# Score products over all 128 rows of a head group, queries zero in the other heads' rows, and 56 products on zeros

**Profile.** How to read it: one execution, slowest core, us unless ns; L and a number is a source line. 1 busy time by engine, 2 the same in 40 slices (tenths; PEclk the granted TensorE clock), 3 DMA queues, 4 the chain that set the end, 5 groups by cost and what they waited for, 6 DMA issues and landing times.

```text
span 213.7 us, 3675 instructions; the slowest of 8 cores (209.0 to 213.7 us)
## 1 busy us (share of the span) xinstructions
PE 195.1 (91%) x1216; PEld 135.0 (63%) x1216; DVE 115.9 (54%) x436; ACT 92.0 (43%) x215; POOL 51.2 (24%) x84
## 2 busy tenths in 40 slices
PE   7489958998999999999999999999999998579994
PEld 2158745534656666655465765577678766469993
DVE  6913886999536344328543965567123303466554
ACT  0934894002433332415431464347757756113320
POOL 8940328999200000000001012112122203110000
PEclk9956999755555555555556655599999999658999
DMA  5399034530020000000000000000000000000000
GB/s 146 107 268 316 6 107 144 161 85 4 1 50 5 0 0 3 2 0 0 5 0 1 0 3 2 2 2 3 2 3 0 3 2 0 0 28 0 2 3 25
DMA packets 6691, 7.95 MB, mean 37 GB/s; under 512 B 784, under 2 KB 6032, under 8 KB 6288
## 3 DMA queue, kind: packets, MB, share of 16 engines
q1 hardware_dynamic: 6384, 6.88, 10.6%
q10 hardware_dynamic: 288, 0.83, 1.4%
HBM read 4.50 MB, written 0.26 MB: 22 GB/s over the span
## 4 chain that ended last, share of the span: by engine, by line
PE 82%; ACT 9%; DVE 3%; issue 3%; DMA 2%; DVEq 0%; ACTq 0%
PE ps L1145 17%; PE ps L1113 14%; PE ps L1234 13%; PE ps L1171 13%; PE ps L1256 7%; PE ps L1155 6%; DMA xs<-x 2%; ACT kop L906 2%; ACT w_head L956 2%; PE ps L1049 2%; PE ps L1181 1%; PE ps L1050 1%; DVE unread L724 1%; PE ps L1056 1%; PE ps L1211 1%
## 5 line engine op out<-in xcount | busy, mean ns | idle before, releaser
L724 DVE CUSTOM_DVE_ANT_0 unread<-ps,hidden_s 128x512 bf16<-128x512 f32 (+1 forms) x96 | 53.9, 597 | 41.6 <-PE ps L1113 41.5
L969 ACT ACTIVATE probs<-ps 128x448 f32<-128x448 f32 (+2 forms) x96 | 45.9, 492 | 47.1 <-PE ps L1155 37.5
L1145 PE MATMUL ps<-qop,kop 32*128 32x256 f32 (+1 forms) x192 | 48.3, 388 | 0.5 <-ACT probs L969 0.5
L1145 PEld LDWEIGHTS ps<-qop,kop 32*128 32x128 f32 x192 | 36.2, 259 | 15.7 <-issue 6.4
L1113 PE MATMUL ps<-kop,qop 32*128 32x512 f32 (+1 forms) x96 | 41.3, 648 | 1.8 <-DVE rowmax L724 1.6
L1171 PE MATMUL ps<-probs,vop 128*32 128x256 f32 (+3 forms) x384 | 28.8, 443 | 0.0
L1113 PEld LDWEIGHTS ps<-kop,qop 32*128 32x128 f32 x96 | 17.5, 258 | 11.9 <-DVE rowmax L724 7.9
L611 POOL TENSOR_TENSOR hid<-shared 128x256 f32<-128x256 f32 x16 | 11.7, 730 | 54.9 <-DVE shared L863 54.9
L1234 PE MATMUL ps<-h_head,w_head 128*128 128x256 f32 x64 | 22.0, 344 | 0.1
L1171 PEld LDWEIGHTS ps<-probs,vop 128*32 128x32 f32 x384 | 12.9, 140 | 11.2 <-issue 7.2
L1234 PE MATMUL ps<-h_head,w_rest 128*128 128x256 f32 x64 | 19.6, 307 | 0.0
(11 more groups left out here) (128 smaller groups left out, 244.4 us busy)
## 6 DMA issues: line engine op xcount, KB each, us to landing
w_s<-w SPq DMA_DIRECT2D x3, 1024.0 KB, 10.4
kop<-kparts SPq DMA_DIRECT2D x12, 128.0 KB, 2.1
qop<-qparts SPq DMA_DIRECT2D x12, 64.0 KB, 1.9
xs<-x SPq DMA_DIRECT2D x4, 128.0 KB, 4.1
hidden_s<-later_params ACTq DMA_DIRECT2D x1, 484.0 KB, 3.9
mix_s<-mix_params ACTq DMA_DIRECT2D x1, 323.5 KB, 4.3
yo<-y SPq DMA_DIRECT2D x4, 64.0 KB, 2.1
xyo<-xy SPq DMA_DIRECT2D x4, 64.0 KB, 2.1
```

Of the source, the lines that this page charges most:

```text
L724: v.tensor_tensor_reduce(out=unread[n % 2][:, 0:end - at], in0=max_b[n % MAX_BANKS][:, 0:end - at], in1=hidden[:, SEQ - W * (t + 1) + at:S ...
L969: a.activation(probs_of(m)[:, i, 0:WIDTH[m]], exp_b[e % EXP_BANKS][:, 0:WIDTH[m]], ACT.Exp, scale=SCALE)\
L1145: last = t_.matmul(exp_b[e % EXP_BANKS][:, at:at + w], head_rows(kop, g, i, slice(jj * P, (jj + 1) * P)), head_rows(qop, g, i, slice(h * H ...
```

**Starting point.**

| | before |
|---|---|
| median of 3 runs | 216.51 us |
| profiled execution, its time | 215.48 us |
| its span on the slowest core | 213.7 us |
| PE (TensorE matmul) busy | 195.1 us, 91% |
| DVE (VectorE) busy | 115.9 us, 54% |
| ACT (ScalarE) busy | 92.0 us, 43% |
| POOL (GpSimd) busy | 51.2 us, 24% |
| PEclk, 40 slices of 5.3 us | 9956999755555555555555655599999999658999 |
| PE's share of the chain that ended last | 82% |

**Reference program.**

```python
h = layernorm(x)
x = x + ((sum(exp(-q*q/2) * exp(-k*k/2), axis=head)) * v) @ Wo + bo   # first block
h = layernorm(x, ln1)
q, k, v = (h @ w).reshape(b, t, 16, 8)           # 16 heads of 8, 4 x 1024 tokens
scores = where(causal, q @ k.T, -inf)            # per head
ctx = softmax(scores / sqrt(8)) @ v
x = x + ctx @ wo + bo
h = layernorm(x, ln2)
x = x + top-2-of-8 experts of h: (silu(h @ w1[e]) * (h @ w2[e])) @ w3[e]
```

**Change tried.**

- `scores` and `exponents` take all 128 rows of a head group. The query operand has four column sets instead of one (`SHARE = 4`), one for each head, with zeros in the rows of the other three heads; the keys operand is as before. The products' columns and counts stay.
- The query projection makes each query in four rows at once (weights widened from 128 to 512 columns, `by_part`), so its product, ScalarE's copy and VectorE's subtraction are four times as wide; the query rows are then placed by four DMAs per chunk. GpSimd clears the wider operand in four pieces.
- The row maxima are laid out on a diagonal of a wider tile and turned with two transposes instead of one.
- Units `qk`, `heads`, `rests` and `rows` are split into one for the queries and one for the keys. PSUM banks of the first stages are reassigned, and some tiles (the residual's, the early experts' hidden) now share memory with others, with the waits that this needs.
- `FILLED` goes from 0.0 to 0.8: 56 products on zeros (128x512, bf16) are put into gaps before the experts. The scheduler's estimates of the changed units are changed too, so its orders differ.

```diff
-FILLED = 0.0
+FILLED = 0.8
+SHARE = 4
+HEAD_ORDER = sorted(range(HG), key=lambda i: (i % SHARE, i // SHARE))
...
+    for n in range(4):
+        pool("zero_queries", n, 0.95 * SHARE / 2)
...
-        pe("qk", c, 0.65, ("turned1", c), *if_(c, ("rests", c - 1)))
-        pe("v", c, 0.43, ("turned1", c), ("qk", c), *if_(c, ("v_out", c - 1)))
-        act("heads", c, 0.45, ("qk", c))
+        pe("q", c, 0.85, ("turned1", c), *if_(c, ("q_rests", c - 1)))
+        pe("k", c, 0.43, ("turned1", c), ("q", c), *if_(c, ("k_rests", c - 1)))
+        pe("v", c, 0.43, ("turned1", c), ("k", c), *if_(c, ("v_out", c - 1)))
+        act("q_heads", c, 0.7, ("q", c), *if_(c, ("q_rows", c - 1)))
+        act("k_heads", c, 0.27, ("k", c))
...
-        pe("scores", n, 0.04 + w / 4500, ("rows", t),
+        pe("scores", n, 0.02 + w / 2400 * SHARE / 4, ("q_rows", t), ("k_rows", t),
...
-            pe("exponents", e, 0.05 + sum(widths) / 3600 + (0.1 if CAUSAL[m] else 0.0), ("max_placed", c),
+            pe("exponents", e, 0.03 + sum(widths) / 2300 * SHARE / 4 + (0.07 if CAUSAL[m] else 0.0), ("max_placed", c),
...
-        kop, qop = sb("kop", [P, NG, SEQ]), sb("qop", [P, NG, OWN])
+        kop, qop = sb("kop", [P, NG, SEQ]), sb("qop", [P, NG, SHARE, OWN])
...
+                    for i in range(HG):
+                        rows = slice(ROWS * i, ROWS * (i + 1))
+                        sp.dma_start(qop[rows, :, i % SHARE, c * WQ:(c + 1) * WQ], qparts[rows, :, :])\
+                            .then_inc(q_rows_in[c], 16)
...
-                    t_.matmul(max_b[n % MAX_BANKS][:, 0:end - at], head_rows(qop, g, i, slice(t * P, (t + 1) * P)),
-                              head_rows(kop, g, i, slice(at, end)), start=True, stop=True).then_inc(sem("scores"), 1)
+                    t_.matmul(max_b[n % MAX_BANKS][:, 0:end - at], queries_of(g, i, slice(t * P, (t + 1) * P)),
+                              keys_of(g, i, slice(at, end)), start=True, stop=True).then_inc(sem("scores"), 1)
...
-                        last = t_.matmul(exp_b[e % EXP_BANKS][:, at:at + w], head_rows(kop, g, i, slice(jj * P, (jj + 1) * P)),
-                                         head_rows(qop, g, i, slice(h * HALF + first, (h + 1) * HALF)),
+                        last = t_.matmul(exp_b[e % EXP_BANKS][:, at:at + w], keys_of(g, i, slice(jj * P, (jj + 1) * P)),
+                                         queries_of(g, i, slice(h * HALF + first, (h + 1) * HALF)),
```

```diff
-                    t_.matmul(bQK[:, W:W + WQ], wq_s, mine, start=True, stop=True)
-                    t_.matmul(bQK[:, 0:W], wk_s, hT[c % 2], start=True, stop=True).then_inc(sem("qk"), 1)
+                    for g in range(NG):
+                        last = t_.matmul(bQ[:, g * WQ:(g + 1) * WQ], wq_s[:, g * P:(g + 1) * P], mine, start=True, stop=True)
+                    last.then_inc(sem("q"), 1)
...
-                def head_rows(op, g, i, columns):
-                    return op[ROWS * i:ROWS * (i + 1), g, columns].bitcast(F32R)
+                def rows_of(i):
+                    return slice(ROWS * SHARE * (i // SHARE), ROWS * SHARE * (i // SHARE + 1))
+
+                def queries_of(g, i, columns):
+                    return qop[rows_of(i), g, i % SHARE, columns].bitcast(F32R)
+
+                def keys_of(g, i, columns):
+                    return kop[rows_of(i), g, columns].bitcast(F32R)
```

More of the change, by code:

```diff
@@ L37 @@
 WARM_UP = 16
-FILLED = 0.0
+FILLED = 0.8
 FILL_FIRST = 25.0
-QUERY_PARTS, KEY_PARTS = (0, 1, 0), (0, 0, 1)
+KEY_PARTS = (0, 0, 1)
+SHARE = 4
 ROWS = 4 * HD
 MAX_ROW, MAX_STEP = 3, 16
+HEAD_ORDER = sorted(range(HG), key=lambda i: (i % SHARE, i // SHARE))
 CONTEXTS = [(g, h) for h in range(2) for g in range(NG)]
 NCTX = len(CONTEXTS)
-MAXIMA = [(c, t, i, 0) for t in range(TH) for c in range(NG) for i in range(HG)] + \
-    [(c, t, i, at) for c in range(NG, NCTX) for t in range(TH, TQ) for at in (0, BANK) for i in range(HG)]
+MAXIMA = [(c, t, i, 0) for t in range(TH) for c in range(NG) for i in HEAD_ORDER] + \
+    [(c, t, i, at) for c in range(NG, NCTX) for t in range(TH, TQ) for at in (0, BANK) for i in HEAD_ORDER]
 LAST_MAX = [max(n for n, u in enumerate(MAXIMA) if u[0] == c) for c in range(NCTX)]
@@ L140, in work_order @@
         act("turned1", c, 0.46, ("turn1", c), *if_(c >= 2, ("v", c - 2)))
[L141 to L143 removed]
+        pe("q", c, 0.85, ("turned1", c), *if_(c, ("q_rests", c - 1)))
[3 more added lines that the diff above has]
+        act("k_heads", c, 0.27, ("k", c))
         act("v_out", c, 0.27, ("v", c), *if_(c == 0, ("ones", 0)))
[L145 removed]
+        dve("q_rests", c, 0.62, ("q_heads", c), *if_(c, ("q_rows", c - 1)))
+        dve("k_rests", c, 0.35, ("k_heads", c))
         if c == 0:
[L147 to L148 removed]
+            dve("mask_cast", c, 0.2, ("k_rests", c))
+        sp("q_rows", c, 1.8, 2.2, ("q_rests", c), *if_(c == 0, ("zero_queries", 0), ("zero_queries", 1)),
+           *if_(c == 2, ("zero_queries", 2), ("zero_queries", 3)))
+        sp("k_rows", c, 1.35, 2.2, ("k_rests", c), *if_(c == 0, ("keys_set", NG - 1)))
     for n in range(EXPERTS):
@@ L237, in work_order @@
                 "turn_z": "z_turned", "gate": "logits", "down": "combine"}
-    shape = {"scores": "rows", "exponents": "rows", "context": "columns"}
+    shape = {"scores": "rows", "exponents": "rows"} if SHARE < 4 else {}
     before = {u: [(kind, ns[i - 1])] if (i := ns.index(n)) else []
@@ L258, in work_order @@
             "squares", "values_out", "square_sum", "features", "coeff", "mix", "mix_out", "x1", "x1_stats", "x1_moments",
-            "x1_variance", "x1_root", "x1_normal", "turn1", "turned1", "qk", "v", "heads", "v_out", "rests", "rows"}
+            "x1_variance", "x1_root", "x1_normal", "turn1", "turned1", "q", "k", "v", "q_heads", "k_heads", "v_out", "q_rests", "k_rests", "q_rows",
+            "k_rows"}
     left = {u: len(units[u][3]) + len(before[u]) for u in units}
@@ L327 @@
 MIX_COLS = 4 * D + D + 7
-LATER_COLS = W + BLOCK + 4 * D + D + EXPERTS
+LATER_COLS = W + BLOCK + NG * P + 4 * D + EXPERTS + 2
 def build_program(nc):
@@ L366, in build_program @@
         unseen_f = later[:, 0:BLOCK]
-        wq_s, wk_s, wv_s, wo_s, fbo_r = (later[:, BLOCK + i * D:BLOCK + (i + 1) * D] for i in range(5))
-        gate_s = later[:, BLOCK + 5 * D:BLOCK + 5 * D + EXPERTS]
+        wq_s, wk_s, wv_s, wo_s, fbo_r = (later[:, BLOCK + i * D:BLOCK + (i + n) * D]
+                                         for i, n in ((0, NG), (NG, 1), (NG + 1, 1), (NG + 2, 1), (NG + 3, 1)))
+        end = BLOCK + (NG + 4) * D
+        gate_s, is_rest, head_sign = (later[:, end + a:end + b] for a, b in
+                                      ((0, EXPERTS), (EXPERTS, EXPERTS + 1), (EXPERTS + 1, EXPERTS + 2)))
         w_s = [sb("w1_s", [P, EXPERTS, HID]), sb("w2_s", [P, EXPERTS, HID])]
@@ L394, in build_program @@
                     for n in range(2)]
-        hid_early = [sb(f"hid{n}", [P, KH, HALF]) for n in range(2)]
-        kparts, qparts = sb("kparts", [P, 2, SEQ]), sb("qparts", [P, 2, OWN])
-        kop, qop = sb("kop", [P, NG, SEQ]), sb("qop", [P, NG, OWN])
+        hid_early = [raw[1][:, n * KH * HALF:(n + 1) * KH * HALF].rearrange("p (k q) -> p k q", k=KH) for n in range(2)]
+        kparts = sb("kparts", [P, 2, SEQ])
+        qparts = sb("qparts", [P, NG, WQ])
+        kop, qop = sb("kop", [P, NG, SEQ]), sb("qop", [P, NG, SHARE, OWN])
         vop = sb("vop", [P, NT, HEADS, 32])
         probs = [sb(f"probs{i}", [P, HG * BANK]) for i in range(NB)]
+        qhead = probs[NB - 1][:, 0:NG * WQ].rearrange("p (g q) -> p g q", g=NG)
         rowmax = sb("rowmax", [P, NG, HG, TQ])
         first_max = sb("first_max", [P, NG, HG, TH])
-        maxparts = [sb(f"maxparts{i}", [P, HG, 2, TH]) for i in range(2)]
-        maxrows = [sb(f"maxrows{i}", [2 * HG * TH, P]) for i in range(2)]
+        maxparts = [sb(f"maxparts{i}", [P, TH, 2 * MAX_ROWS]) for i in range(2)]
+        maxrows = [sb(f"maxrows{i}", [MAX_ROWS, HALF]) for i in range(2)]
         unread = [sb(f"unread{i}", [P, BANK], BF16) for i in range(2)]
         recip = sb("recip", [P, TQ, HG])
-        y0, xy0 = sb("y0", [BLOCK, NT, D]), sb("xy0", [BLOCK, NT, D])
+        y0, xy0 = (flat[0:BLOCK, (8 + 4 * n) * W:(12 + 4 * n) * W].rearrange("p (t d) -> p t d", t=NT) for n in range(2))
         yo, xyo = sb("yo", [P, TQ, D]), sb("xyo", [P, TQ, D])
@@ L423, in build_program @@
         unseen = sb("unseen", [P, 2, BLOCK], BF16)
-        bT0, bAB, bV, bC, bO, bT1, bQK, bV2 = (ps[:, i, :] for i in range(8))
+        bTV, bAB, bC, bO, bT1, bQ, bK, bV2 = (ps[:, i, :] for i in range(8))
+        bT0, bV = bTV[:, 0:W], bTV[:, W:2 * W]
         max_b = [ps[:, MAX_BANK + i, :] for i in range(MAX_BANKS)]
@@ L438, in build_program @@
         w_in = [sem(f"w{n}_loaded") for n in range(2)]
-        rows_in = [sem(f"rows_placed{c}") for c in range(NC)]
+        q_rows_in, k_rows_in = ([sem(f"{n}_rows_placed{c}") for c in range(NC)] for n in "qk")
```

(82 more changed lines are left out.)

51 lines of the change are left out of this document (30 added, 21 removed).

**Forecast.** The prediction took TensorE at the low clock to bound the kernel from 43 to 140 us. Its terms summed as 216.5 - 28 + 3 - 1 = 190.5 us, stated as 190 us, range 176 to 204.

**Effect.** The kernel now needs 14.5% less time.

The kernel after the change took 185.16 us (median of 4 runs, 183.93 to 185.69) against 216.56 us before (4 runs, 215.91 to 217.1). The ratio is 0.855, with a 95% interval of 0.849 to 0.861: 31 us less. The profiled execution took 185.01 us, its span on the slowest core 183.2 us.

The account below looks back on a forecast made before the run.

Parts of the forecast that it names:

- The clock as the limit of the middle: From 43 to 140 us TensorE at the low clock (0.50 to 0.59) bounds; the clock follows how much array works.
- The gain in the middle: From 43 to 140 us: 28 us won of a possible 37, nearly nothing of it from 43 to 60 us.
- 0.54 from the score products: Exponent product 0.19 us instead of 0.35 at the lifted clock; the 80 us from 60 to 140 shrink to 43.
- the wider query work: Ahead of the first scores: wider query products, copies, subtractions, POOL clears and more DMA bytes add 3 us.
- the products on zeros: In the first stages: 56 products on zeros may win back about 1 us of the low clock.
- The way to a slower kernel that it named: Attention clock stays 0.5 (narrow context products, PE waits for DVE); longer start and zero products cost 5: 222 us; slower 0.10.

**Why the prediction was right.**

**The cause, stated outright.** The score products went from 32 to 128 rows, and that kept TensorE at 2.4 GHz where it had run at 1.2 GHz. With the 32 rows put back alone, in the same order, the kernel took 247.5 us in its profiled execution instead of 185.0; the granted clock fell from 1.00 to 0.50 between 34 and 42 us and was 0.50 from 60 to 180 us, with TensorE busy for 117.9 of those 120 us. With 128 rows it was 0.98 over the 85 us from 61 to 146, again with TensorE busy all the time. With 32 or 64 rows the clock, once lost in a pause of TensorE, was low on all eight cores from 62 to 120 us; with 128 rows it was back on all eight by 66 us. The Trainium skill's page "TensorE: Matmul & The Clock Gate", Part 1, says that the clock gate is set by how busy TensorE has been recently. The falls while TensorE stood still agree with that; the 120 busy us at 0.50 don't, if busy is read as the profile shows it. Before the change, too, the clock rose for some 3 us and fell again by 119 us with TensorE busy throughout. There the measurement decides: over how many rows the products ran counted. Whether the rows themselves do it, or something else that comes with a product on part of the array, no run parts.

**The clock as the limit of the middle.** The prediction read this from two neighbouring stretches of the kernel before, both with TensorE busy for over 98%: one at 0.50 to 0.59, mostly of 32-row score products and 32-column context products, and one at 1.00, with the experts' 128x128 products among them. That was right. Of the two kinds of narrow product only the score products were changed, and that was enough. With the score products over 64 rows the clock still stayed at 0.50 from 62 to 120 us, without a gap in TensorE's work.

**The gain in the middle, sized too small.** The prediction took 28 us of a possible 37, as the clock might return late; VectorE, with 40.2 us of work in the 80 us to be shortened, it took for no limit. The clock did return late ahead of the attention, but not within it, and the possible gain itself was put too low. From the first to the last context product the time fell from 118.3 to 77.7 us, by 40.6. If the 38 us that already had the high clock before the change kept their length, some 80 us became some 40: the full factor of the clock, where the prediction took 0.54 from the score products and stopped at 43. VectorE filled up to 17.7 of 20 us and did not become the limit.

**The step that was missing.** For all that lies before the attention the prediction added 2 us, 3 for the wider query work less 1 by the products on zeros. That part grew by 9.2 us: VectorE's subtraction with two SBUF inputs stood for 11.7 us, behind 16 GpSimd subtractions in a row that read SBUF. The new schedule had put all 16 right where the first maxima are split; before the change at most nine of them stood in a row on the slowest core, and VectorE's operations beside them took 1.6 us at most. With these 16 held back until the first four contexts' maxima were split, the kernel took 175.9 us instead of 185.2. The Trainium skill's page "SBUF — State Buffer", section "Who interferes with whom", says that a VectorE instruction with two SBUF inputs contends with a GpSimd instruction that reads SBUF; this agrees. The same page of the Trainium skill, section "Summary: rules for kernel authors", has the one that issues second blocked until the first finishes; here it was blocked for 16 instructions, 0.7 us each. What let VectorE through between them before the change, and not after it, stays open.

**The start.** Predicted were 3 us for the wider query work and 1 us back by the products on zeros. In the median of the eight cores the first score product started at 31.9 us before the change, at 34.8 us without the products on zeros and at 33.4 us with them: 2.9 us lost and 1.4 won back. These two terms were sized about right. In the whole kernel the products on zeros are worth about 1 us (186.3 without, 185.2 with).

**The sum.** Forecast were -28 + 3 - 1 = -26; the spans show -40.6 + 9.2 + 0.9 = -30.5. The time came out near the forecast partly by luck: two misses, 12.6 us too little gain and 7.2 us more loss ahead of the attention than the 2 us forecast, went against each other. The way to a slower kernel that it named, a clock held low by the narrow context products, did not come about: they stayed 32 columns wide, and the clock was high.

**What to carry to other kernels.**

Where TensorE looks busy but the granted clock is at its half level, look at how many rows its products fill: padding the contraction to 128 rows with zeros cost no time per product here and made the stretch twice as fast. The work to lay out such zeros cost about 3 us ahead of the first scores. Products on zeros to fill gaps gave about 1 us; where the clock was low, 21 of them took 0.61 us each. Look at the clock of all cores: whether a short pause of TensorE cost it differed from core to core in the same execution. When a change moves a long row of GpSimd operations, look for small VectorE operations on SBUF beside it, above all one that TensorE waits for.

**What the runs showed of the hardware.**

- Half the rows were not half a remedy: with 64 rows the clock, lost on three cores in the long pause of TensorE from some 50 to 60 us and on five in a short one between 30 and 34 us, was 0.50 from 62 to 120 us on all eight. With 128 rows both pauses cost the clock too, on all eight and on three cores, and it was back by 66 us and by 38 us (on the slowest core 0.96 within 64 to 66 us, after work had begun again at 60.5).
- Three quarters of a 128-row product's query rows hold zeros, and the clock was high all the same.
- A VectorE operation of 0.17 us can be held off for 11.7 us by GpSimd operations of 0.7 us each in a row. It need not be so: before the change a copy beside nine of the same operations took 0.42 us. And it isn't only operations with two inputs: a copy of 128x8 values was held off for 11.8 us on one core after the change, for 3.8 to 10.8 us on all eight cores with 64 rows, and for 11.1 us and more on all eight with everything planned for 32 rows.
